# Routed expert results added into the output by indirect DMAs with an add, instead of a gather-and-mix stage; all shared tiles ahead of the routed ones

## The edit

The mixing stage, `yslot_d` and `shared_d` are gone. All ten shared tiles (nine of 256 rows, one of 128) come first and store their results with the residual straight into `out`. A slot's row has two more columns, the number of its token and its weight; pad slots carry numbers of 256 spare rows behind the output, which the host cuts off. The scatters go by choice, with a wait for the first 19 before the weights of the second choice are written. A routed result is multiplied by its weight at eviction, in two ScalarE instructions, and GpSimd adds it into `out` by two indirect DMAs with `compute_op=ALU.add`, each tile's behind the landing of the one before. The last four weight pieces are placed at steps 7 and 8 instead of step 5. The first routed tile is loaded and transposed in the shared phase's last step.

```diff
@@ -47,8 +47,12 @@
 PIECE = 1536
 PIECES = 3 * EXPERTS
 EARLY_PIECES = 2 * CHUNKS
-SLOT_TILES = (TOP * ROWS + ROUTED * (FFN_TILE - 1)) // FFN_TILE
-SLOTS = SLOT_TILES * FFN_TILE
+ROUTED_TILE = 256
+SLOT_TILES = (TOP * ROWS + ROUTED * (ROUTED_TILE - 1)) // ROUTED_TILE
+SLOTS = SLOT_TILES * ROUTED_TILE
+SLOT_HALVES = ROUTED_TILE // P
+SLOT_COLS = DIM + 2
+SLOT_ID, SLOT_WEIGHT = DIM, DIM + 1
 
 NEVER = -3e38
 TAKEN = -1e30
@@ -56,19 +60,15 @@
 
 
 
-SHARED_EARLY = 6
-SHARED_LATE = ROWS // FFN_TILE - SHARED_EARLY
-PHASES = (("shared", SHARED_EARLY, FFN_TILE), ("routed", SLOT_TILES, FFN_TILE),
-          ("shared", SHARED_LATE, FFN_TILE), ("shared", 1, ROWS % FFN_TILE))
-STARTS = [sum(p[1] for p in PHASES[:n]) for n in range(len(PHASES))]
-FIRST_TOKEN = [0, 0, SHARED_EARLY * FFN_TILE, (SHARED_EARLY + SHARED_LATE) * FFN_TILE]
+SHARED_TILES = -(-ROWS // FFN_TILE)
+LAST_SHARED = ROWS - (SHARED_TILES - 1) * FFN_TILE
+PHASES = (("shared", SHARED_TILES), ("routed", SLOT_TILES))
+STARTS = (0, SHARED_TILES)
 
 GATES = (0, 512, 1024)
 UPS = (256, 768, 1280)
 
-ALL_TILES = sum(p[1] for p in PHASES)
-
-LATE_AT = {2: (16, 17), 3: (18, 19), 5: (20, 21, 22, 23)}
+LATE_AT = {2: (16, 17), 3: (18, 19), 7: (20, 21), 8: (22, 23)}
 
 W_SCALE = 64.0
 H_SCALE = 4.0
@@ -90,6 +90,15 @@
         self.reuses = reuses
         self.step = at - start if peeled else None
         self.first = peeled and at == 0
+
+
+def width_of(phase, t):
+    if PHASES[phase][0] == "routed":
+        return ROUTED_TILE
+    return FFN_TILE if t.k < SHARED_TILES - 1 else LAST_SHARED
+
+
+FIRST_ROUTED = Tile((0, 0), STARTS[1], STARTS[1], False, True)
 
 
 def pipeline(engine, count, stages, start=0, straight=False):
@@ -201,20 +210,20 @@
         ("best", [P, TILES], F32), ("best_code", [P, TILES], F32),
         ("second", [P, TILES], F32), ("second_code", [P, TILES], F32), ("chosen", [P, 2, TILES], F32)])
     assert used <= small_end, (used, small_end)
-    (xn_all,), used = region(small_end, [("xn_all", [P, TILES, DIM], F32)])
+    (xn_all, token_ids, weight, pos), used = region(small_end, [
+        ("xn_all", [P, TILES, SLOT_COLS], F32), ("token_ids", [P, TILES], F32), ("weight", [P, TOP, TILES], F32), ("pos", [P, TOP, TILES], I32)])
     assert used <= base + PIECES * 2 * PIECE * 2
 
-    (xTs, xg, xh, silu, prod, hT, yo, weight, pos, bounds), used = region(top, [
+    (xTs, xg, xh, silu, prod, hT, yo, bounds), used = region(top, [
@@ -231,9 +240,7 @@
 
     attn_d = dram("attn_d", (ROWS, DIM))
     h1_d = dram("h1_d", (ROWS, DIM))
-    xslot_d = dram("xslot_d", (SLOTS, DIM))
-    yslot_d = dram("yslot_d", (SLOTS, DIM))
-    shared_d = dram("shared_d", (ROWS, DIM))
+    xslot_d = dram("xslot_d", (SLOTS, SLOT_COLS))
 
     def sem(name):
         return ctx.enter_context(nc.semaphore(name))
@@ -412,42 +416,49 @@
 
         def keep_normalised(t):
             sp.wait_ge(xn_ready, t.n + 1)
...
         sp.wait_ge(o_made, 4 * CHUNKS)
-        for dst, src in ((wr32, a["router"]), (rb_row, a["router_bias"].partition_broadcast(P)),
-                         (rev, a["rev"].partition_broadcast(P)), (slt, a["slt"]), (ones, a["ones"])):
-            sp.dma_start(dst[:], src).then_inc(route_loaded, 16)
+        for dst, src in ((wr32[:], a["router"]), (rb_row[:], a["router_bias"].partition_broadcast(P)),
+                         (rev[:], a["rev"].partition_broadcast(P)), (slt[:], a["slt"]), (ones[:], a["ones"]),
+                         (token_ids[:], a["token_ids"])):
+            sp.dma_start(dst, src).then_inc(route_loaded, 16)
         pipeline(sp, TILES, [(0, load_residual), (1, store_h1), (2, keep_normalised)])
         for stored, count in stored_counts(h1_stored, TILES):
             sp.wait_ge(stored, count)
 
 
...
+                         ).then_inc(xg_loaded[0][t.slot], 16)
+
+        def store_shared(t):
+            halves = width_of(0, t) // P
+            sp.wait_ge(y_out, t.n + 1)
+            sp.dma_start(out[bass.ds(t.k * FFN_TILE, halves * P), :].rearrange("(s p) d -> p s d", p=P),
+                         yo[:, t.slot, 0:halves]).then_inc(y_stored[t.slot], 16)
+
+        def load_slots(t):
+            if t.step is None or t.step >= 1:
+                sp.wait_ge(y_out, t.n - 1)
+            if t.step is None or t.step >= 2:
+                sp.wait_ge(ids_ready, t.k - 1)
+            sp.dma_start(xg[:, t.slot, 0:SLOT_HALVES],
+                         xslot_d[bass.ds(t.k * ROUTED_TILE, ROUTED_TILE), :].rearrange("(s p) d -> p s d", p=P)
+                         ).then_inc(xg_loaded[1][t.slot], 16)
+
+        def load_first_slots(t):
+            if t.step == SHARED_TILES - 1:
+                sp.wait_ge(scattered, 16 * TOP * TILES)
+                load_slots(FIRST_ROUTED)
+
+        def load_later_slots(t):
+            if t.step != 0:
+                load_slots(t)
 
         def load_late_pieces(t):
             for n in LATE_AT.get(t.step, ()):
@@ -456,26 +467,10 @@
                     sp.wait_ge(late_ready, late - 1)
                 sp.dma_start(w_stage[:, late % 2], a["pieces"][n]).then_inc(late_loaded[late % 2], 16)
 
-        for phase, (kind, count, _) in enumerate(PHASES):
-            if kind == "routed":
-                sp.wait_ge(scattered, 16 * TOP * TILES)
-            early = [(0, load_late_pieces)] if phase == 0 else []
-            pipeline(sp, count, [(0, load_input(phase))] + early + [(2, store_result(phase))], STARTS[phase], phase == 0)
-            if phase == 1:
-
-                sp.wait_ge(late_ready, PIECES - LATE_FIRST)
-        for stored, count in stored_counts(y_stored, ALL_TILES):
-            sp.wait_ge(stored, count)
-        for t in range(TILES):
-            if t >= 2:
-                sp.wait_ge(half_mixed, t - 1)
-            sp.dma_start(base_t[:, t % 2], rows_of(shared_d, t)).then_inc(base_loaded[t % 2], 16)
-            if t:
-                sp.wait_ge(mixed_ready, t)
-                sp.dma_start(rows_of(out, t - 1), mixed[:, (t - 1) % 2]).then_inc(out_stored[(t - 1) % 2], 16)
-        sp.wait_ge(mixed_ready, TILES)
-        sp.dma_start(rows_of(out, TILES - 1), mixed[:, (TILES - 1) % 2]).then_inc(out_stored[(TILES - 1) % 2], 16)
-        for stored, count in stored_counts(out_stored, TILES):
+        pipeline(sp, SHARED_TILES, [(0, load_residual_pair), (0, load_late_pieces), (2, store_shared), (1, load_first_slots)],
+                 STARTS[0], True)
+        pipeline(sp, SLOT_TILES, [(0, load_later_slots)], STARTS[1], True)
+        for stored, count in stored_counts(y_stored, SHARED_TILES):
             sp.wait_ge(stored, count)
 
     @block.gpsimd
@@ -508,33 +502,62 @@
                                         ).then_inc(prob_ready, 1)
 
 
-        pool.wait_ge(row_zero, 1)
-        pool.dma_start(xslot_d.rearrange("(n p) d -> p n d", p=P),
-                       zero_row[:].unsqueeze(1).to_broadcast([P, SLOTS // P, DIM])).then_inc(slots_zero, 16)
+        pool.dma_start(zero_row[:], a["pad_rows"]).then_inc(pads_loaded, 16)
+        pool.wait_ge(pads_loaded, 16)
+        pool.dma_start(out[ROWS:ROWS + ROUTED_TILE, :].rearrange("(s p) d -> p s d", p=P),
+                       zero_row[:, :, 0:DIM]).then_inc(spare_zero, 16)
+        for half in range(SLOT_HALVES):
+            pool.dma_start(xslot_d.rearrange("(n s p) d -> s p n d", p=P, s=SLOT_HALVES)[half],
+                           zero_row[:, half].unsqueeze(1).to_broadcast([P, SLOT_TILES, SLOT_COLS])
+                           ).then_inc(slots_zero, 16)
         pipeline(pool, CHUNKS, [(1, shares)])
 
         pool.wait_ge(x4_ready, TILES)
-        pool.wait_ge(slots_zero, 16)
+        pool.wait_ge(slots_zero, 16 * SLOT_HALVES)
         nc.gpsimd.memset(prod[:], 0.0).then_inc(prod_zero, 1)
 
         for kept, count in stored_counts(xn_kept, TILES):
             pool.wait_ge(kept, count)
+        pool.wait_ge(route_loaded, 16 * 6)
+        nc.gpsimd.tensor_copy(xn_all[:, :, SLOT_ID], token_ids[:]).then_inc(token_ids_placed, 1)
+        pool.wait_ge(token_ids_placed, 1)
         pool.wait_ge(pos_ready, 1)
-        for t in range(TILES):
-            for choice in range(TOP):
+        pool.wait_ge(weight_ready, 1)
+        for choice in range(TOP):
+            if choice:
+                pool.wait_ge(scattered, 16 * TILES * choice)
+            nc.gpsimd.tensor_scalar(xn_all[:, :, SLOT_WEIGHT], weight[:, choice], 1 / (W_SCALE * H_SCALE), 1.0,
+                                    ALU.mult, ALU.mult).then_inc(weight_placed, 1)
+            pool.wait_ge(weight_placed, choice + 1)
+            for t in range(TILES):
                 pool.indirect_dma_start(xslot_d[:], bass.IndirectOffsetOnAxis(ap=pos[:, choice, t:t + 1], axis=0),
                                         xn_all[:, t], None).then_inc(scattered, 16)
 
-        pool.wait_ge(late_ready, PIECES - LATE_FIRST)
-        for stored, count in stored_counts(y_stored, STARTS[2]):
-            pool.wait_ge(stored, count)
-        for t in range(TILES):
-            if t >= 2:
```

(205 more changed lines are left out.)

47 lines of the change are left out of this document (25 added, 22 removed).

## What the kernel has to compute

```python
def _expert(h, g, u, d):
    return jnp.einsum('...i,hi->...h', jax.nn.silu(h @ g.T) * (h @ u.T), d)
shared_out = _expert(x, sg, su, sd)
logits = x @ wr.T + rb
probs = jax.nn.softmax(logits, axis=-1)
scores, idx = jax.lax.top_k(probs, TOP_K)                # 2 of 7
scores = scores / scores.sum(axis=-1, keepdims=True)
w = jnp.sum(scores[..., None] * jax.nn.one_hot(idx, E_ROUTED, dtype=x.dtype), axis=-2)
out = shared_out
for e in range(E_ROUTED):
    out = out + w[..., e:e + 1] * _expert(x, rg[e], ru[e], rd[e])
...
h = h + _L0_ffn_ref(_layernorm(h, axis=-1), ...)         # inner size 704
```

## Where the time went without the edit

| | us |
|---|---|
| time, median of 3 (lowest, highest) | 985.36 (985.12, 985.5) |
| span of the profiled execution, from the first instruction to the last | 983.5 |
| PE busy in all | 713.5 (73%) |
| PE busy from 470 to 530 | 46.7 of 60 |
| PE busy from 520 to 570 | 26.5 of 50 |
| PE busy from 930 to 984 | 0 of 54 |
| 38 scatters, start of the first and of the last | 469.4, 521.8 |

### Profiler output for the unedited kernel

One profiled execution on the slowest core, in us unless ns is written; L12 is line 12 of the kernel. 1 busy time (PEld: TensorE's weight loads), 2 busy tenths in 40 slices (PEclk: granted clock), 3 DMA queues, 4 the chain that ended last, 5 costly groups with the idle time before them and its releaser, 6 DMA issues.

```text
span 983.5 us, 18999 instructions
## 1 busy us (share of the span) xinstructions
PE 713.5 (73%) x6420; PEld 576.4 (59%) x6420; DVE 464.7 (47%) x1009; ACT 369.5 (38%) x654; POOL 120.8 (12%) x123
## 2 busy tenths in 40 slices
PE   3656664788888872348685599999999999999400
PEld 2444442567776662226564478888888888878300
DVE  4688772265555552565443334444434444434333
ACT  3465652345445442333233233333333333333100
POOL 2010111000000000000771000000000000010165
PEclk9899996778888876557798789999999999999855
DMA  5223226533333222551555101111111111111265
GB/s 157 69 95 102 90 70 220 159 90 91 91 91 90 90 87 65 174 167 38 176 189 182 43 23 44 44 43 43 43 43 43 43 43 43 43 55 44 70 183 154
DMA packets 76223, 89.17 MB, mean 91 GB/s; under 512 B 26372, under 2 KB 66220, under 8 KB 76052
## 3 DMA queue, kind: packets, MB, share of 16 engines
q1 hardware_dynamic: 70916, 72.05, 23.4%
q0 software_dynamic: 5264, 16.52, 5.1%
HBM read 53.02 MB, written 33.03 MB: 87 GB/s over the span
## 4 chain that ended last, share of the span: by engine, by line
PE 35%; DVE 18%; DMA 17%; issue 9%; ACT 8%; POOL 6%; SPq 3%; DVEq 2%; ACTq 1%; POOLq 0%
PE banks L1254 17%; PE banks L1273 7%; DMA xg<-xslot_d 6%; POOL xslot_d L525 4%; DMA attn_d<-ob 4%; PE banks L1086 3%; DMA picked<-yslot_d,pos 3%; PE banks L1158 2%; PE banks L1126 2%; SPq L376 2%; PE banks L1220 2%; ACT silu L693 2%; DVE prod L986 2%; ACT expert_w L641 1%; DVE q L837 1%
## 5 line engine op out<-in xcount | busy, mean ns | idle before, releaser
L1254 PE MATMUL banks<-xh,expert_w 128*128 128x256 f16 x1650 | 195.3, 275 | 1.5 <-DVE xh L972 1.5
L1273 PE MATMUL banks<-expert_w,hT 128*128 (+3 forms) x1242 | 160.0, 276 | 38.0 <-DVE hT L1001 37.2
L1254 PEld LDWEIGHTS banks<-xh,expert_w 128*128 x1650 | 160.8, 99 | 26.2 <-issue 7.0
L1273 PEld LDWEIGHTS banks<-expert_w,hT 128*128 128x128 f16 (+1 forms) x1242 | 118.1, 98 | 63.7 <-DVE hT L1001 38.8
L693 ACT ACTIVATE silu<-banks 128x512 f32<-128x512 f32 (+1 forms) x105 | 61.9, 590 | 173.9 <-PE banks L1254 173.8
L986 DVE SCALAR_TENSOR_TENSOR prod<-banks,silu 128x512 f32<-128x512 f32 (+1 forms) x70 | 47.8, 683 | 130.2 <-ACT silu L693 130.0
L1001 DVE TENSOR_TENSOR hT<-prod,hT 128x512 f16<-128x512 f32 (+1 forms) x105 | 71.9, 685 | 73.2 <-ACT hT L703 73.2
L1126 PE MATMUL banks<-xnT,mqk 128*128 128x304 f16 (+1 forms) x384 | 74.3, 360 | 36.6 <-DVE q L837 27.4
L703 ACT ACTIVATE hT<-prod 128x512 f16<-128x512 f32 (+1 forms) x105 | 65.5, 624 | 93.2 <-DVE prod L986 57.4
L535 POOL DMA_INDIRECT picked<-yslot_d,pos x38 | 36.9, 972 | 417.3 <-DMA yslot_d<-yo 358.6
L1086 PE MATMUL banks<-wtok,zT 128*128 128x256 f16 x342 | 45.5, 293 | 52.0 <-DVE zT L765 52.0
(11 more groups left out here) (141 smaller groups left out, 766.2 us busy)
## 6 DMA issues: line engine op xcount, KB each, us to landing
w_stage<-in_pieces SPq DMA_DIRECT2D x24, 768.0 KB, 5.7
pix<-in_patches SPq DMA_DIRECT2D x19, 384.0 KB, 3.0
xslot_d<-zero_row POOLq DMA_DIRECT2D x1, 6400.0 KB, 24.9
xg<-xslot_d SPq DMA_DIRECT2D x25, 256.0 KB, 2.8
yslot_d<-yo SPq DMA_DIRECT2D x25, 256.0 KB, 2.9
h_d<-h SPq DMA_DIRECT2D x19, 128.0 KB, 1.7
v_d<-v SPq DMA_DIRECT2D x19, 128.0 KB, 1.7
vbd<-v_d SPq DMA_DIRECT2D x64, 38.0 KB
```

The lines of the kernel that those rows point to most:

```text
L1254: last = nc.tensor.matmul(banks[:, bank, FFN_TILE * block:FFN_TILE * block + width], pieces(d, wp, slice(cols + P * block, cols + P * bloc ...
L1273: last = nc.tensor.matmul(banks[:, 5 + half, 0:DIM], hT[0:rows, t.slot, hp, block, P * half:P * half + P], pieces(2, wp, slice(DIM * block ...
```

## Forecast, written ahead of the run

The prediction took TensorE's feed of 34.5 expert tiles, the routing and the mixing tail to set the end. Its terms summed as 985.4 - 51 (tail) - 5 (routing) - 6 (boundaries) + 9 (routed tiles) = 932 us, between 917 and 953.

## On the chip

The edit saved 5.7% of the run time.

| | before | after |
|---|---|---|
| time, median (lowest to highest), us | 985.34 (985.12 to 985.5) | 929.57 (926.24 to 932.21) |
| ratio to before, 95% interval | | 0.943 (0.9406 to 0.9454) |
| span of the profiled execution (its own time), us | 983.5 | 926.1 (928.14) |
| first expert matmul starts at | 446.4 | 453.1 |
| routed matmuls of gate and up, first to last start | 567.6 to 872.5 | 604.4 to 908.3 |

The kernel is 55.8 us faster. The busy shares in 40 slices, now of 23.2 us each (three rows of the page of the changed kernel): TensorE works in the last slice but the very end, and GpSimd is busy in two tenths of every slice of the routed stage with its adds, where it had been idle.

The account below looks back on a forecast made before the run.

Parts of the forecast that it names:

- the tail: Behind TensorE's last work near 922.5 us: the 61 us of mixing go, 10 us replace them, a gain of 51.
- the routing: Scatters run under shared tiles: 26 us of stall and slow clock saved, less late pieces and boundary, a gain of 5.
- the boundaries: The two boundaries behind the routed tiles go, where TensorE stands 3 us or more at a time: a gain of 6.
- the routed tiles: Two-instruction weighted eviction and adds sharing DMA engines with the load cost 0.2 to 0.5 us per tile, 9 over 25.
- The left tail: After the change, eviction of the last tile, two indirect issues of about 1 us and a landing remain: 10 us.
- the 6 that were allowed: Landing of the last add at the end: 3 us if adds go like the gathers, with 6 allowed.
- the forecast had 26: In the routing, stall and slow clock around the wait of four weight pieces for the scatters: 26 us saved.
- forecast 16: In the routing, the late weight pieces still cost about 8 us for each pair, 16 in all.
- forecast 5: The boundary where the routed tiles begin still costs 5 us.
- The way to the other side: Routed loop: if a pair of adds takes 15 us instead of 6, adds set the pace, about 1000 us; slower: 0.06.

## Review

### Why the prediction was right, and where its terms were off

The prediction was 932 us, within 917 to 953, made of four terms: 51 us gained in the tail, 5 in the routing, 6 at the boundaries between phases, and 9 lost in the routed tiles. The time was 929.57 us. Total and main mechanism held: the tail is the gain, and the adds fit into the time of a tile. Single terms did not. By the profiles, the tail gave 47.3 us instead of 51 and the routing 9.5 instead of 5, a delay of 6.7 us ahead of the expert stage was not seen, and the loss of 9 in the routed tiles did not come. That the total still lies 2.4 us from the forecast is in part luck: 10.0 and 4.5 us too good and 6.7 and 3.7 us too bad cancel for the most part.

**The main cause: the mixing stage is off the end.** With the gathers, the sums and the store of routed results put back into the changed kernel, and all else left as changed, it took 985.41 us, against 985.06 of the kernel before beside it and 929.57 of the changed one. So the adds in place of the mixing stage are worth 55.8 us, the whole of the gain, and the rest of the change (order, placement of the late pieces, weighting at eviction, wide rows) together nothing, 1.0007 (0.9989 to 1.0026) times the time before. By the profiles the adds are worth 48.6 us in the tail (61.4 against 12.8) and 7.0 in the routed stage (310.9 against 303.9). The nothing of the rest is a balance: 9.2 us gained in the routing and 6.2 at the boundaries, 7.8 lost ahead of the expert stage, 6.0 in the routed stage and 1.3 in the tail. The mixing stage runs with TensorE idle, 60.1 us from the last matmul to the end in the kernel before and 61.4 with the stage put back. An add can start when its own tile is evicted, so 24 of 25 tiles are added under matmuls, and 12.8 us are left.

In the kernel before, not everything had to be stored first: the gathers wait for the routed results alone, and four of the 38 were issued from 881.3 us on, under the late shared tiles. The fifth came 42.9 us behind the fourth, because it needs a buffer that VectorE's sums set free, and these stand behind the last shared tile in VectorE's program (start us, us, engine, line; in brackets the idle time before and what ended it):

```profile
885.16 0.95 POOL L535 DMA_INDIRECT picked<-yslot_d,pos  x1 [0.30 <-issue]
928.98 0.95 POOL L535 DMA_INDIRECT picked<-yslot_d,pos  x1 [42.86 <-DVE mixed L1035]
```

So a part of the stage might have run under those tiles by another order of the sums. That way was not tried, and what it would give stays open.

**The tail (51 forecast).** The stretch from the last matmul to the end fell from 60.1 to 12.8 us, a gain of 47.3 us. Of the 3.7 us that are missing, 0.9 lie in the tail before, which was read as 61 us, from the start of the last matmuls near 922.5 and not from their end at 923.4. The left tail was forecast at 10 us and is 2.8 longer. Issues were put at 1 us each, as the gathers', and took 1.55; a landing came 3.8 us from the start of its issue, inside the 6 that were allowed. The sum of these steps reaches 920.1 us, 6.8 behind the last matmul, of a span that ends at 926.1. The DMA engines are idle in the 6 us behind and the trace shows nothing else there, and that is where the term was off. In the kernel before, which ends in a plain store issued at 980.07 us with a landing of 1.8, the same rest is 1.6 us.

**The routing (a net gain of 5 forecast).** From the first step of the routing on VectorE to the first routed matmul it was 121.2 us before and 151.4 after, with 3.5 shared tiles more in it. A shared tile has no load and no transposes in its way and takes 11.34 us where nothing holds it up, not the 12.24 of a routed one, as the same step of two tiles in a row shows in the kernel before (start us, us, engine, line):

```profile
889.28 2.78 PE L1254 MATMUL banks<-xTs,expert_w 128*128 128x256 f16 x24
900.62 2.78 PE L1254 MATMUL banks<-xTs,expert_w 128*128 128x256 f16 x24
```

With 5.7 us for the half tile, an estimate from the times of its matmuls, that is 39.7 us of work, and the stretch lost 9.5 us. Before, the last four weight pieces waited for the scatters and TensorE for them: 16.4 us of idle TensorE, 3.8 of matmuls at a lower granted clock behind it, and 7.6 of waits where the routed tiles begin came to 27.8 us, where the forecast had 26. In their place are 14.2 us for the four pieces in two pairs (forecast 16) and 3.6 where the routed tiles begin (forecast 5). That scatters would end under shared tiles was right: the last was issued at 532.6 us, though all began 6.7 us late, and the first of the four pieces landed at 557.6 us. The saving hangs on the step at which these pieces are asked for and not on the order of the tiles alone: with all shared tiles first and the four pieces back at the fifth step, they waited for the scatters again, and the kernel took 940.31 us, 10.7 more. By the profiles 7.3 of the 9.5 us went.

**The boundaries (6 forecast).** Two phases behind the routed tiles are gone. From the last routed gate and up matmul to the last matmul of all it was 50.9 us before, with 39.7 of shared tiles in it, so 11.2 of waits and of filling and emptying the pipeline, and 5.0 after: 6.2 us gained, as forecast.

**The routed tiles (a loss of 9 forecast).** The stage took 304.9 us before and 303.9 after (303.9 and 303.2 in two other runs with the same routed tiles). The forecast saw the price and not what pays it. The price is real: with weighted eviction and wide rows but a plain store in place of the adds, the stage took 310.9 us, 6.0 more than before. There, the eviction was 0.83 us where it was 0.59, and the load of the next slots, which waits for it, 3.0 us in the median where it was 2.8. In the kernel before, wide rows by themselves already raised the load to 2.9 us and the stage by 2.3, of which 1.1 also came in a profile with the old rows and only the fill split in two. A part of the price is paid by an edit that the forecast did not mention: SyncE's part of the routed loop is now written out tile by tile, and the load starts 0.02 us behind the end of the eviction instead of 0.17 (720.76 to 720.78, and 720.41 to 720.58 before). The adds gave back 7.0: with a 256 KB store no longer issued behind each load, the load fell to 2.6 us even with wide rows. Why an add beside it hurts less than a store was not tried by itself. The timelines of one tile agree with a matter of when: the transfers of load and add or store, in the changed kernel and then in the one before (start us, us, engine, line):

```profile
720.78 0.36 SPq L450 DMA_DIRECT2D xg<-xslot_d  x1
721.22 1.55 POOL L547 DMA_INDIRECT out<-yo,ids  x1 [6.36 <-ACT yo L742]
```

```profile
720.58 0.38 SPq L438 DMA_DIRECT2D xg<-xslot_d  x1
721.16 0.39 SPq L448 DMA_DIRECT2D yslot_d<-yo  x1
```

The store's issue was over 0.97 us behind the start of the load's, and it moves 256 KB. The first add's issue is over only at 722.77 us, 0.63 us before the load lands at 723.40, and it moves half as much. With each tile added twice, when adds are under way through most of a tile, the load took 2.9 us in the median.

The Trainium skill, in "DMA: Bandwidth & Descriptors", section "How a descriptor splits into AXI transactions", has a descriptor that does not start on a multiple of 256 bytes fetch from the boundary below, at extra cost. Most rows of 1032 bytes start off such boundaries, and the trace agrees in direction: with them alone the load took 2.9 us where it took 2.8. The same page, in "Rules for kernel authors", says of an accumulating DMA that another write to the same bytes, landing while it is under way, is lost, and has the later one wait for the earlier one's semaphore. The kernel does so, each tile's adds wait for those before, and no run here leaves the wait out; what the traces show is its price: at one pair per tile the adds do not stand in the chain of waits of the routed loop, at two they set its pace.

**The start (nothing forecast).** The first expert matmul came at 453.1 us instead of 446.4, 6.7 us that the forecast lacked. The delay arises between 160 and 195 us: the fill of the slots in DRAM keeps the 16 DMA engines full until about 185 us instead of 177, and attention's loads of values queue behind it, one issue of theirs taking 13.0 and the next 5.5 us where it was 10.0 and 1.4. Loading the pad rows at the program's start did not cure it (928.29 us, with the first expert matmul at 454.8). Wide rows alone and two fill DMAs alone, each in the kernel before, left attention where it was (first row sum at 386.2 and 386.8 us, against 387.9). The cause within the new fill stays open.

By the spans the account closes: 47.3 in the tail, 9.5 in the routing, 6.2 at the boundaries and 1.0 in the routed tiles, less 6.7 ahead of them, is 57.3 us, against 983.5 - 926.1 = 57.4.

**The way to the other side.** The forecast had the adds set the pace if a tile's pair took 15 us. They take 5.7 us, and with the step for the next token numbers 6.5 of the 12.2 us of a tile. With each tile added twice, one pair behind the other, the round was 12.51 us in the tile looked at, the chain ran through the adds, and the time was 948.37 us. So that way was open, at a little under twice the work per tile.

### What to carry to other kernels

A stage that gathers all results for a last sum costs its full length at the end when nothing is left to run beside it: here 60 us, though four of its 38 gathers were issued early, as the sums stood behind the last tile. Adding each tile's results where they belong costs the end the adds of one tile, as long as issue, landing and whatever else the issuing engine does fit into the time of a tile; here the room was a little under a factor of two. When work is held back by a transfer, what counts is at which step it is asked for, so move it behind the point where the transfer lands. Look at every other load when a store beside it goes or comes. And when tiles move from one stretch to another, price them by their own time: 11.34 us here and not 12.24, which would have put 3 us into the wrong term.

### What was not expected of the hardware

An indirect DMA with an add on rows of 1 KB took 1.55 us of GpSimd for 128 rows, where gathers and scatters of 128 such rows took 0.95 to 0.97, and it landed 3.8 us from the start of the issue in the median, against 2.8 of the gathers in the kernel before (3.1 with the mixing stage put back). Rows of 1032 bytes in place of 1024 raised the load of 256 slots from 2.8 to 2.9 us, and the time of the kernel by 3.2 us (ratio 1.0019 to 1.0061). The two kernels here that end in an indirect add show 6 us between the last landing and the end of the span: 920.1 to 926.1 in the changed kernel, and 937.0 to 943.1 with each tile added twice. In the two looked at that end in a plain store, the kernel before and the one with the mixing stage put back, it is about 2 us: the engines are idle from about 982 and 981 us, and the spans end at 983.5 and 983.2.
